# Down projection of the feed-forward layer by seven products instead of eight, and a new order of the Q, K, V tiles in attention

## The edit

The down product is now also taken by seven products. A unit is 256 tokens (two tiles of 128, left and right) by 1024 output columns, over 22 pairs of hidden tiles; each of the seven products has one 128x128 by 128x512 matmul for each pair, so a unit is 154 matmuls, and there are 16 units. VectorE forms five sums of z for each pair of units in the gate/up stage (dve_zsum), and seven forms of z are stored instead of four blocks. For the weights ScalarE casts two 1024-wide parts of each pair and VectorE forms five 512-wide tiles from them (act_wd, dve_wd); nine pairs are made beside the last gate/up units. Units 0, 7 and 8 go pair by pair with seven PSUM banks, as fast as the weights are made or given up; the other units go product by product. The z operand comes through four buffers of 5.6 KB per partition. Only the left half of y is stored in DRAM; y of the right half is normalized and added to x1 in quarters of a row, with loads and stores on GpSimd's queue.

In attention, the Q/K units are spread evenly over the first 63 chunks and the V units over chunks 6 to 53, the scores wait for each chunk's own tiles, and the casts of the output weights are moved to fit.

```diff
--- before.py
+++ after.py
-WO_AT = {(12, 1): [4, 5], (12, 2): [6], (12, 3): [7], (13, 0): [0], (13, 2): [1, 2],
-         (13, 3): [3], (14, 0): [8], (14, 2): [9]}
+WO_AT = {(12, 1): [0], (12, 2): [1], (12, 3): [2], (13, 0): [3], (13, 1): [4], (13, 2): [5],
+         (13, 3): [6], (14, 0): [7], (14, 3): [8], (15, 0): [9]}
+WO2_AT = {(15, 1): [12, 13], (15, 2): [14, 15], (15, 3): [10, 11]}
...
+    nch = NCH * NH
+    fill = [[] for _ in range(nch)]
+    for i in range(8 * (NH - 1)):
+        fill[i * (nch - 1) // (8 * (NH - 1))].append(("qk", 1 + i // 8, i % 2, i // 2 % 4))
     for g in range(1, 4):
-        for h, vs in ((4 * g - 3, range(0, 6)), (4 * g - 2, range(6, 11)), (4 * g - 1, range(11, 16))):
-            quota[h] = [("v", g, v) for v in vs]
-    for h in range(NH):
-        todo = [("qk", h + 1, kind, q) for kind in range(2) for q in range(4)] if h + 1 < NH else []
-        todo += quota.get(h, [])
-        n, slot, used = len(todo), 0, 0
-        for c in range(NCH):
-            parts = [[("sc", h, c, 0), ("sc", h, c, 1)], [("sc", h, c, 2), ("sc", h, c, 3)], []]
-            if before is not None:
-                parts[1].insert(0, ("nm", before))
-                parts[2] += [("tp", before), ("pv", before)]
-            for part in parts:
-                out += [x for x in part if x[0] != "pv"]
-                slot += 1
-                while used < slot * n // 12:
-                    out.append(todo[used])
-                    used += 1
-                out += [x for x in part if x[0] == "pv"]
-            if c == 1 and h + 2 < NH:
-                out.append(("cast", "q", h + 2))
-                out.append(("cast", "k", h + 2))
-            out += [("cast", "wo", k) for k in WO_AT.get((h, c), ())]
-            if h == NH - 1 and c < 3:
-                out += [("wo2", 10 + 2 * c), ("wo2", 11 + 2 * c)]
-            if c >= 2 and h % 4 == 0 and h + 4 < NH:
-                out += [("cast", "v", h // 4 + 1, 2 * (c - 2)), ("cast", "v", h // 4 + 1, 2 * c - 3)]
-            before = 4 * h + c
+        for v in range(NST):
+            fill[16 * (g - 1) + 6 + v * 15 // 16].append(("v", g, v))
+    out, before = [], None
+    for i in range(nch):
+        h, c = divmod(i, 4)
+        parts = [[("sc", h, c, 0), ("sc", h, c, 1)], [("sc", h, c, 2), ("sc", h, c, 3)], []]
+        if before is not None:
+            parts[1].insert(0, ("nm", before))
+            parts[2] += [("tp", before), ("pv", before)]
+        todo = fill[i]
+        put = {0: [0, 0, 0], 1: [1, 0, 0], 2: [1, 0, 1], 3: [1, 1, 1], 4: [1, 2, 1]}[len(todo)]
+        for part, n in zip(parts, put):
+            out += [x for x in part if x[0] != "pv"]
+            out += todo[:n]
+            todo = todo[n:]
+            out += [x for x in part if x[0] == "pv"]
+        for w in range(2, NH):
+            if i == 8 * (w - 2) * (nch - 1) // (8 * (NH - 1)) + 1:
+                out += [("cast", "q", w), ("cast", "k", w)]
+        if i % 16 in (4, 5) and i < 48:
+            g = i // 16 + 1
+            out += [("cast", "v", g, 2 * (i % 16 - 4)), ("cast", "v", g, 2 * (i % 16 - 4) + 1)]
+        out += [("cast", "wo", k) for k in WO_AT.get((h, c), ())]
+        out += [("wo2", k) for k in WO2_AT.get((h, c), ())]
+        before = i
...
+NU = 16
+BYPAIR = (0, 7, 8)
+KORD = ["1", "2", "3", "5", "4", "7", "6"]
+KBANK = {0: [0, 1, 2, 3, 4, 5, 6], 7: [4, 5, 6, 0, 1, 2, 7], 8: [3, 4, 5, 6, 0, 1, 2]}
+CHUNK = [(3 * i, min(3, NPAIR - 3 * i)) for i in range(8)]
...
+ZLOADS = []
+for _u in range(NU):
+    if _u in BYPAIR:
+        ZLOADS += [(_u, _i, dmm(_u, _a + _n)) for _i, (_a, _n) in enumerate(CHUNK)]
+    else:
+        ZLOADS += [(_u, _m, dmm(_u, _i + 1)) for _i, _m in enumerate("3215476")]
+ZLOAD = {(x[0], x[1]): i for i, x in enumerate(ZLOADS)}
...
+    z_d = nc.dram_tensor("zs", [8, P, 7, NPAIR, P], BF16, kind="Internal").ap()
+    y_d = nc.dram_tensor("ys", [S, E // 2], F32, kind="Internal").ap()
...
+        ZR = [placed(f"ZR{i}", 2816, BF16, at) for i, at in enumerate((120576, 126208, 202496, 182016))]
+        RS = [placed(f"RS{i}", 2048, U8, 65536 + 2048 * i) for i in range(3)]
+        TM = [placed(f"TM{i}", 1024, BF16, 71680 + 2048 * i) for i in range(2)]
+        DX, DY, Q0, Q1 = (placed(n, 512, F32, 169728 + 2048 * i)
+                          for i, n in enumerate(("DX", "DY", "Q0", "Q1")))
+        SDB = placed("SDB", 1024, F32, 177920)
+        BNF = placed("BNF", 24 * NST, F32, 102144)
+        Y0 = [placed(f"Y0{i}", 512, F32, 65536 + 2048 * i) for i in range(2)]
+        X1 = [placed(f"X1{i}", 512, F32, at)
+              for i, at in enumerate((69632, 71680, 73728, 75776, 99072))]
...
+            e.wait_ge(f_mm, 7 * (NUNIT - 2))
+            for i, (u, x, _) in enumerate(ZLOADS):
+                if i >= 4:
+                    e.wait_ge(d_mm, ZLOADS[i - 4][2])
+                if i == 0:
+                    e.wait_ge(z_w[0], 112 * NPAIR)
+                if u == 4 and x == "3":
+                    e.wait_ge(z_w[1], 112 * NPAIR)
+                if u in BYPAIR:
+                    a, n = CHUNK[x]
+                    e.dma_start(ZR[i % 4][:, 0:7 * n * P].rearrange("p (s c) -> p s c", s=7),
+                                z_d[u % 8, :, :, a:a + n, :].rearrange("p s k c -> p s (k c)")
+                                ).then_inc(zr_ld[i % 4], 16)
                 else:
-                    e.wait_ge(wd_ca, 44)
-                    e.wait_ge(wd_cd, 44)
-                e.wait_ge(x1_w[st % 2], 8 * NST)
-                e.dma_start(CFs(2 + st % 2), x1_d[rows(st), :]).then_inc(x1_ld[st % 2], 16)
+                    e.dma_start(ZR[i % 4][:], z_d[u % 8, :, int(x) - 1]
+                                .rearrange("p k c -> p (k c)")).then_inc(zr_ld[i % 4], 16)
...
+            for n in range(4 * NST):
+                ft, q = divmod(n, 4)
+                st = token_tiles(ft // 2)[ft % 2]
+                e.wait_ge(o_rdy, n + 1)
+                e.dma_start(out_d[rows(st), q * 512:(q + 1) * 512], X1[n % 5][:]
+                            ).then_inc(out_w[n % 5], 16)
+                if ft + 1 < NST:
+                    if q in (1, 2):
+                        pool_y0(e, ft + 1, q - 1)
+                    pool_x1(e, n + 4)
...
+        def dve_zsum(e, n, i):
+            s = ZS[n % 2]
+            z11, z21, z12, z22 = s[2][:], ZT[1][:], ZT[0][:], s[3][:]
+            if i == 0:
+                e.wait_ge(z_rdy, 4 * n + 4)
+                e.tensor_tensor(s[0][:], z11, z22, ALU.add)
+            elif i == 1:
+                e.tensor_tensor(s[1][:], z12, z22, ALU.add)
+            elif i == 2:
+                e.tensor_tensor(s[4][:], z11, z21, ALU.add)
+            elif i == 3:
+                e.tensor_tensor(s[5][:], z12, z11, ALU.subtract)
+            else:
+                e.tensor_tensor(s[6][:], z21, z22, ALU.subtract).then_inc(zs_rdy, 1)
...
+        def dve_wd(e, g):
+            t = WD[g % NPAIR]
+            b12, b21 = TM[g % 2][:, 0:512], TM[g % 2][:, 512:1024]
+            e.wait_ge(wd_cv, 2 * g + 2)
+            e.tensor_tensor(t["1"], t["2"], t["5"], ALU.add)
+            e.tensor_tensor(t["3"], b12, t["5"], ALU.subtract)
+            e.tensor_tensor(t["4"], b21, t["2"], ALU.subtract)
+            e.tensor_tensor(t["6"], t["2"], b12, ALU.add)
+            e.tensor_tensor(t["7"], b21, t["5"], ALU.add).then_inc(wd_dv, 1)
...
+        def dve_final(e, u, side):
+            ft = 2 * (u - 8) + side
+            st = token_tiles(u)[side]
+            e.wait_ge(y_bn, 4 * u + 3 + side)
+            c = BN[side]
+            if ft >= 2:
+                e.wait_ge(o_rdy, 4 * (ft - 1))
+            e.bn_aggr(BNT[:, 32 * side + 24:32 * side + 26], BNF[:, 24 * st:24 * st + 24]
+                      ).then_inc(f_va, 1)
+            e.wait_ge(f_rs, ft + 1)
+            ys = (Y0[0], Y0[1], Q1, DY) if side else (Y0[0], Y0[1], DX, Q0)
+            for q in range(4):
+                n = 4 * ft + q
+                if q < 2:
+                    e.wait_ge(y0_ld[q], 16 * (ft + 1))
+                tick(e.tensor_scalar(ys[q][:], ys[q][:], c["m"], c["rs"],
+                                     ALU.subtract, ALU.mult))
+                e.wait_ge(x1_ld[n % 5], 16 * (n // 5 + 1))
+                e.wait_ge(dvc, nd)
+                e.tensor_tensor(X1[n % 5][:], X1[n % 5][:], ys[q][:], ALU.add
+                                ).then_inc(o_rdy, 1)
+        def dve_taken(e, u):
+            b, a, c, d = (dbank(u, m) for m in "5476")
+            e.wait_ge(d_b, ntaken(u) + 1)
+            e.wait_ge(d_mm, dmm(u, 2))
+            e.tensor_tensor(DX[:], DX[:], pbank(a), ALU.subtract).then_inc(d_w, 1)
+            e.wait_ge(d_w, ntaken(u) + 1)
+            e.wait_ge(d_mm, dmm(u, 3))
+            y_free(e, u, 3)
+            e.tensor_tensor(DY[:], DX[:], pbank(c), ALU.add).then_inc(d_t, 1)
+            e.wait_ge(d_t, ntaken(u) + 1)
+            e.wait_ge(d_mm, dmm(u, 4))
+            dve_scaled(e, u, 0, Q0, pbank(b), 1)
```

(196 more changed lines are left out.)

337 lines of the change are left out of this document (142 added, 195 removed).

## The program it belongs to

```python
# x: (8, 2048, 2048); one sequence per core
x = x + layernorm(attn(layernorm(x), w_qkv, w_out))   # 16 heads of 128, window 512
x = x + layernorm(ffn(layernorm(x)))

def attn(x):           # chunks of C = 512 queries; each sees its own and the previous chunk
    q, k, v = split_heads(x @ w_qkv.T)
    s = q_chunk @ k_two_chunks.T / sqrt(128)          # band 0 <= j - i <= 512
    return (softmax(s) @ v_two_chunks) @ w_out.T

def qlinear(x, wq, scale):                            # wq: integers 0..255
    return x @ ((wq - 128) * scale[:, None]).T

def ffn(x):            # 2048 -> 5632 -> 2048
    return qlinear(silu(qlinear(x, wq_gate, s_gate)) * qlinear(x, wq_up, s_up), wq_down, s_down)
```

## The kernel as it stood

| | before |
|---|---|
| time, median of 3 runs | 3176.95 us (lowest 3174.07) |
| the profiled execution's own time | 3172.77 us |
| span of the profiled execution, slowest core | 3171.2 us |
| spans of the eight cores | 3155.0 to 3171.2 us |
| TensorE matmul busy | 2846.3 us, 90% |
| VectorE busy | 1483.3 us, 47% |
| ScalarE busy | 899.6 us, 28% |
| mean DMA rate | 97 GB/s |
| chain that ended last | PE 76%, DMA 11%, DVE 6%, issue 4% |

### Its profile

How to read it: one execution, slowest core, us unless ns; L and a number is a source line. 1 busy time by engine, 2 the same in 40 slices (tenths; PEclk the granted TensorE clock), 3 DMA queues, 4 the chain that set the end, 5 groups by cost and what they waited for, 6 DMA issues and landing times.

```text
span 3171.2 us, 41041 instructions; the slowest of 8 cores (3155.0 to 3171.2 us)
## 1 busy us (share of the span) xinstructions
PE 2846.3 (90%) x14528; PEld 1365.0 (43%) x14816; DVE 1483.3 (47%) x2358; ACT 899.6 (28%) x1439; POOL 160.8 (5%) x220
## 2 busy tenths in 40 slices
PE   6999999999987999799999999999984999398884
PEld 3445445445444444344444444444432444143332
DVE  6443443443455578655555556555551111222323
ACT  3433333333333233323333333333322000300000
POOL 0000000000000000000000000000000000000000
PEclk9999999999998999899999999999997999799997
DMA  7421121121233455211111111111123232355564
GB/s 242 144 106 36 46 107 36 58 95 36 71 110 104 147 184 166 73 47 47 41 46 41 47 41 47 47 41 42 35 54 130 101 115 90 103 200 207 207 241 171
DMA packets 68726, 309.10 MB, mean 97 GB/s; under 512 B 12848, under 2 KB 24496, under 8 KB 43952
## 3 DMA queue, kind: packets, MB, share of 16 engines
q1 hardware_dynamic: 40560, 202.11, 19.6%
q0 software_dynamic: 19328, 81.80, 8.0%
q10 hardware_dynamic: 8640, 22.55, 2.3%
HBM read 224.64 MB, written 81.79 MB: 97 GB/s over the span
## 4 chain that ended last, share of the span: by engine, by line
PE 76%; DMA 11%; DVE 6%; issue 4%; ACT 2%; DVEq 0%; ACTq 0%; SPq 0%; POOL 0%; POOLq 0%
PE ps L1148 33%; PE ps L1042 14%; PE ps L1201 11%; PE ps L1050 7%; DMA ys<-AT 5%; PE ps L1133 5%; DMA CF<-ys 3%; DMA WDS<-wdT 2%; PE ps L1103 2%; PE ps L1092 2%; DVE PT L620 1%; PE ps L1073 1%; ACT PR L865 1%; DVE BNT L499 1%; DMA XT<-x 1%
## 5 line engine op out<-in xcount | busy, mean ns | idle before, releaser
L1201 PE MATMUL ps<-BB,AT 128*128 128x512 bf16 x2007 | 461.9, 389 | 136.0 <-DVE SM L765 54.3
L1042 PE MATMUL ps<-AT,WQK 128*128 128x512 bf16 x1997 | 467.8, 386 | 3.2 <-issue 0.4
L1201 PEld LDWEIGHTS ps<-BB,AT 128*128 128x128 bf16 x2048 | 203.6, 100 | 391.4 <-issue 162.9
L598 DVE TENSOR_REDUCE STT<-ps 128x1 f32<-128x640 f32 (+4 forms) x256 | 178.6, 737 | 311.9 <-PE ps L1077 192.7
L1042 PEld LDWEIGHTS ps<-AT,WQK 128*128 128x128 bf16 x2048 | 197.8, 99 | 225.6 <-issue 15.8
L1050 PE MATMUL ps<-WV,AT 128*128 128x512 bf16 x992 | 229.0, 382 | 2.7 <-DVE WV L581 0.7
L865 ACT ACTIVATE PR<-ps,STT 128x640 bf16<-128x640 f32 (+4 forms) x256 | 184.3, 724 | 94.0 <-DVE STT L598 94.0
L1133 PE MATMUL ps<-WO,AO 128*128 128x512 bf16 x875 | 193.4, 379 | 1.1
L620 DVE COPY PT<-ps 128x1024 bf16<-128x1024 bf16 (+2 forms) x176 | 96.6, 579 | 183.4 <-PE ps L1092 181.7
L784 DVE SCALAR_TENSOR_TENSOR AT<-AT 128x1024 f32<-128x1024 f32 x32 | 39.1, 1222 | 294.8 <-ACT AT L988 294.8
L1201 PE MATMUL ps<-SM,AT 128*128 128x512 bf16 x753 | 170.0, 379 | 0.8
(11 more groups left out here) (130 smaller groups left out, 3894.3 us busy)
## 6 DMA issues: line engine op xcount, KB each, us to landing
CF<-wl SPq DMA_DIRECT2D x48, 1024.0 KB, 7.3
AT<-zTs SPq DMA_DIRECT2D x32, 1408.0 KB, 9.5
WR<-wgu SPq DMA_DIRECT2D x44, 512.0 KB, 3.6
zTs<-ZB POOLq DMA_DIRECT2D x88, 256.0 KB, 3.6
XT<-x SPq DMA_DIRECT2D x16, 1024.0 KB, 6.4
CF<-woutT SPq DMA_DIRECT2D x16, 1024.0 KB, 7.0
CF<-x SPq DMA_DIRECT2D x16, 1024.0 KB, 6.9
x1s<-YO POOLq DMA_DIRECT2D x16, 1024.0 KB, 8.8
```

The lines of the kernel that those rows point to most:

```text
L598: e.reduce_max(nb[i % 16], ps0[:, (t % 2) * 1024:(t % 2) * 1024 + n], axis=AX.X, negate=True).then_inc(mx_rdy, 1)
L1042: ins = e.matmul(o, w[:, k * P:(k + 1) * P], h1T(k, q * 512, 512), start=(k == 0), stop=(k == NKE - 1))
L1201: ins = e.matmul(ps0[:, (st % 2) * 1024 + n * 512:(st % 2) * 1024 + (n + 1) * 512], AT[:, lo:lo + P], wd_ap(kt)[:, n * 512:(n + 1) * 512], ...
```

## Measured

The edit saved 6.6% of the run time.

| | before | after |
|---|---|---|
| time, median | 3175.51 us | 2964.97 us |
| ratio to before, 95% interval | | 0.9336 [0.9315, 0.9358] |
| span of the profiled execution, slowest core | 3171.2 us | 2961.9 us |
| TensorE busy | 2846.3 us, 90% | 2767.9 us, 93% |
| VectorE busy | 1483.3 us, 47% | 1681.7 us, 57% |

One of the four executions of each kernel was in the slow state (3618.42 and 3462.06 us); the medians include it, the ratio is of the other three of each.

A forecast was written before the change was run, and what follows sets the result against it. TensorE was taken to set the end in the down stage, with gaps between its matmuls. Savings of 76 + 85 + 17 + 15 + 8 + 22 - 5 = 218 us gave 2958 us, between 2918 and 3020 us.

The forecast's parts named there:

- fewer matmuls: Down stage: seven products need 2464 matmuls instead of 2816, at 0.216 us each, 76 us less.
- gaps for the down weights: Down stage: TensorE's idle of about 50 and 54.3 us for weight casts shrinks to about 10 us each, 85 us less.
- waits in the second half of the down stage: Down stage, second half: z on its own queue cuts 32.5 us of waits for z to 15, 17 us less.
- tail after the last matmul: End of the kernel: the 37 us without matmuls lose one trip of y through DRAM, 15 us less.
- half clock after gaps: Down stage: clock ramps after the weight gaps give 8 us.
- attention: Last attention head, which has no filler: spreading the units evenly should give 22 us.
- gate and up, with the sums of z: Gate and up stage: the extra sums of z on VectorE cost perhaps 5 us.
- way to the other side: Down stage: second half held to 230 GB/s lasts 358 us, not 266; with other holdups near 3190 us; slower chance 0.02.

## Afterwards

### Why the prediction was right in its total and wrong in its parts

The forecast was 2958 us with a range of 2918 to 3020 us, and the change made the kernel 210.5 us faster, to 2964.97 us. Three causes carry this. The new attention order alone took the kernel from 3175.5 to 3113.6 us, 62 us. In the down stage seven products instead of eight are 2464 instead of 2816 matmuls at 0.216 us, 76 us. Making the weights pair by pair beside the products closed two gaps, 75 us in the traces; with each set of weights made whole before its first product instead, the time went back up from 2964.6 to 3063.1 us. The stage bounds of the two traces sum to the difference of the spans: 61.5 - 1.3 + 4.4 + 144.7 = 209.3 us.

| term | forecast, us | traces, us |
|---|---|---|
| fewer matmuls | 76 | 75.9 |
| gaps for the down weights | 85 | 101.3 - 26.8 = 74.5 |
| waits in the second half of the down stage (0.6 us of the 45.9 lie in the first) | 17 | 32.5 - 45.9 = -13.4 |
| tail after the last matmul | 15 | 37.6 - 23.8 = 13.8 |
| half clock after gaps (what is left) | 8 | -6 |
| attention | 22 | 61.5 |
| gate and up, with the sums of z | -5 | 4.4 |
| projection | 0 | -1.3 |

**Fewer matmuls: right.** The weight loads in the down stage are 2816 before and 2464 after, and 371 of them pass in 80 us in both. The term is the matmuls' own time; what a product is worth depends on the place. In a run that takes one product once more in each of 13 units, the six units of the first half got 25.9 us longer in the trace for 28.5 us of matmuls, and the seven of the second only 8.3 us for 33.2 us.

**Gaps for the weights: right mechanism, 10 us too large.** The forecast set two ScalarE casts of 1.14 us for a pair against 1.5 us of TensorE and left 20 us of waits; 26.8 us stand in the units that go pair by pair, 8.7 of them for weights, 6.7 for z and 8.9 for ScalarE's copy of unit 7's output. A pair by itself takes more than the two casts: in the run that made each set of weights whole before its first product, 3.1 us over 50 us. ScalarE waits there 8.8 us after its own casts, before it sends a load of later weights, and 5.1 us for VectorE; without a load to send, pairs followed each other in 2.1 us. Beside the products most of that is hidden. What the nine pairs made ahead do for it wasn't tried by itself.

**Waits in the second half: wrong, by 30 us.** The step that failed was that z on a queue of its own would turn 32.5 us of waits into 15. At z itself it did more: TensorE waits for z no longer there, as z's queue no longer stands behind loads of x1, which waited 332 us for VectorE before. Two things were wrong. The first is the price of the traffic: the forecast wanted 309 GB/s and took that for 0.85 of the DMA engines, from 230 GB/s at a share of 0.63. In the changed kernel 246 GB/s already take 0.89, so 309 would need an estimated 1.12 of the engines. The last seven units move 71.6 MB in 296.2 us, where their 1078 matmuls at 0.216 us are 233 us. The transfers are in smaller packets (3.9 KB in the mean there, 7.2 KB in the second half before); whether that is why the same share carries fewer bytes wasn't tried. The second is the place: the effect was sought at z. It came out at the row normalization: loads of x1 and y and stores of the output land in 6.4 to 6.9 us there, VectorE waits 83.5 us for them (62.5 for y, 21.0 for x1), and TensorE 38.9 us for VectorE, at a granted clock of 0.91 over that stretch. That the traffic is the larger part, the run with half the z bytes in the last seven units and every other transfer unchanged shows: it was 26.3 us faster, and TensorE's wait fell to 15.1 us. Giving y's loads another queue made it 26 us slower, with the waits moved to x1; why it became slower stays open. Four more x1 buffers, tried beside half the z bytes, gave 9 us more, within overlapping intervals; with all of z's bytes they weren't tried, so how much the chain of stores and x1 loads costs there stays open too. That an extra product costs so little there fits this: TensorE is mostly not the limit in that stretch. The forecast's way to the other side, a second half at 230 GB/s, comes to 92 us by its own numbers (358 less 266) and 126 us would be left of its gain; what else would eat that had no price.

The Trainium skill, "DMA: Bandwidth & Descriptors", section "Anatomy of one DMA — SWDGE (gpsimd) path", puts one such DMA at about 2.0 us plus bytes over 436 GB/s. By that an uncontended 128 KB store would take an estimated 2.3 us and a 256 KB one 2.6 us. Here the 128 KB stores of z, at a DMA share near 0.2, landed in 2.9 us, which is near it; the 256 KB transfers of the second half took 6.4 to 6.9 us at a share of 0.84, and 5.2 to 6.6 us at 0.71 with half the z bytes. By this estimate over half of their time at the share of 0.84 comes with the load on the engines.

**Tail: right.** 37.6 us between the last matmul and the end became 23.8 us; in the changed kernel y of the right half no longer goes through DRAM, which wasn't tried by itself.

**Half clock: wrong in sign.** Two long gaps became many short ones, and in the stretches of 20 us that hold those of the second half the granted clock is often 0.68 to 0.91. What is left of the stage, beyond matmuls at full rate, waits and tail, is 20 us before and 26 us after.

**Attention: right direction, 39 us too small.** The forecast looked at the last head alone, which had no Q, K or V units. But the whole stage had waits that the even spread removes: the score matmuls waited 41.5 us for exp in 40 places, and 1.8 us after. Of the 41.5 us, 32.8 lie before 980 us, ahead of the last head. From the output of the last chunk of the head before it to the end, the last head even takes longer, 38.2 us instead of 31.9: three Q/K units, 48 matmuls or 10.4 us, now stand there and cost 6.4 us. By this estimate only about 4 us of the gain are idle time filled in the last head, and the rest comes from the heads before it. Against that, the transposes wait for the copy out of PSUM 31.5 us instead of 22.8. All waits of TensorE in this stage together fall by 36 us. The other 25 us can't be told apart by waits; in the traces TensorE's busy time from 80 us to the end of attention falls from 874.2 to 856.0 us for the same matmuls. The granted clock bears a part of that, with 0.75 and 0.74 in the last 40 us of attention before, and 0.76 in the last 20 us alone after.

**Gate and up: the cost wasn't there.** VectorE rises from 46 to 52 us of 80, still under TensorE, and the stage is 4.4 us shorter. In the run with the new attention order alone, which keeps the old down stage, it took 1080.1 us, as before; so the 4.4 us come with the new down stage. In the trace before, 2.6 of them are a wait of TensorE at 2365.8 us for ScalarE's copy out of PSUM, which stood behind four casts of down weights.

So the total came out within 7 us because terms for attention and for gate and up that were 39 and 9 us too small met down terms that were together 56 us too large. That these cancelled was luck: nothing in the forecast tied the one to the other.

### What to carry to other kernels

When a matmul-bound stage gets fewer matmuls, the same bytes have to pass in less time. Work out the rate they need, and the share of the DMA engines from transfers of the size that will run (here 230 GB/s took 0.63 of them before and 246 GB/s took 0.89 after), and look for its price at whatever waits on small transfers in turn (here loads of 256 KB behind stores of 256 KB), not only at TensorE's own operand. Weights that are made by two engines in turn are cheap beside matmuls and dear by themselves (8.7 us of waits against 113.5), so the first unit after each new set should consume them pair by pair. And filler work should be judged over the whole pipeline: read where the latency-bound matmuls wait (here the scores for exp) in every head, not only where filler is missing altogether.

### What the runs showed of the hardware that was not expected

- With the loads of y moved to a queue of their own, while the DMA engines were busy 0.84 of the time, the kernel became 26 us slower: the median landing of a store went from 6.9 to 7.5 us, and the waits of VectorE moved from y (62.5 to 2.6 us) to x1 (21.0 to 98.9 us).
- The same share of the DMA engines carried fewer bytes when the packets were smaller: 213 GB/s at 0.60 in the second half before (7.2 KB a packet), 242 GB/s at 0.84 after (3.9 KB). That the packets are the cause wasn't tried.
- Pairs of casts of 1.15 and 1.13 us followed each other in 2.1 us with no load sent between them, and in 2.75 us where the engine waited for its own cast and then sent a load.
- With nine x1 buffers, beside half the z bytes, the median landing of x1 rose from 5.2 to 8.4 us at almost the same time of the kernel: loads sent out earlier took longer to land.
